# Expanding 1x1 convolution as float32r passes, coordinates' chain in the third tap of the next step

**Profiler page.** How to read it: one execution, slowest core, us unless ns; L and a number is a source line. 1 busy time by engine, 2 the same in 40 slices (tenths; PEclk the granted TensorE clock), 3 DMA queues, 4 the chain that set the end, 5 groups by cost and what they waited for, 6 DMA issues and landing times.

```text
span 2830.1 us, 39439 instructions
## 1 busy us (share of the span) xinstructions
PE 2749.0 (97%) x12960; PEld 1518.7 (54%) x12960; DVE 2276.2 (80%) x5216; ACT 1225.2 (43%) x2466; POOL 1241.1 (44%) x1159
## 2 busy tenths in 40 slices
PE   8969999999999999999999999999999999999998
PEld 3435555555555555555555555555555555555552
DVE  2148888888888888888888888888889888888871
ACT  1124444444444444444444444444444444444442
POOL 2046544444444444444444444444444555555530
PEclk9989999999999999999999999999999999999999
DMA  8679988889888899888889988889988888888861
GB/s 328 227 278 343 328 304 303 325 325 333 305 312 298 321 331 328 313 314 303 306 326 325 332 305 309 299 326 327 332 306 295 303 316 317 314 317 318 316 230 77
DMA packets 263691, 864.38 MB, mean 305 GB/s; under 512 B 31810, under 2 KB 72898, under 8 KB 255168
## 3 DMA queue, kind: packets, MB, share of 16 engines
q0 software_dynamic: 165888, 604.05, 60.0%
q1 hardware_dynamic: 79168, 190.68, 18.7%
q10 hardware_dynamic: 18432, 67.12, 6.0%
HBM read 747.72 MB, written 114.02 MB: 304 GB/s over the span
## 4 chain that ended last, share of the span: by engine, by line
PE 93%; DVE 4%; issue 1%; DMA 1%; ACT 1%; SPq 0%; POOL 0%; DVEq 0%; POOLq 0%; ACTq 0%
PE psR L529 15%; PE psA L416 15%; PE psD L509 9%; PE psV L490 9%; PE psD L510 9%; PE psD L511 9%; PE psR L563 9%; PE psR L580 5%; PE psR L542 4%; PE psA L457 3%; PE psR L586 3%; DVE val L947 2%; DVE y L930 1%; PE psD L457 1%; PE psA L437 1%
## 5 line engine op out<-in xcount | busy, mean ns | idle before, releaser
L379 POOL DMA_INDIRECT corners<-corner_tables,samples_in x1152 | 1226.2, 1064 | 1489.1 <-DVE val L947 1056.8
L947 DVE SCALAR_TENSOR_TENSOR val<-corners,samples_in,val 128x256 f32<-128x256 f32 x3456 | 1417.3, 478 | 30.0 <-ACT val L697 24.6
L711 ACT ACTIVATE valT_hi<-psV 128x512 fp32r<-128x512 f32 x576 | 311.6, 593 | 912.8 <-PE psD L511 691.9
L957 DVE TENSOR_TENSOR valT_lo<-psV,valT_hi 128x512 fp32r<-128x512 f32 x576 | 370.5, 685 | 239.0 <-ACT valT_hi L711 222.2
L697 ACT ACTIVATE val<-corners,samples_in 128x256 f32<-128x256 f32 x1152 | 490.4, 503 | 32.9 <-DMA corners<-corner_tables,samples_in 29.1
L509 PE MATMUL psD<-valT_hi,w_hi 128*128 128x512 f32 x1152 | 483.4, 420 | 0.4 <-DVE valT_lo L957 0.4
L529 PE MATMUL psR<-deformed,w_sb 128*128 128x512 f32 x1024 | 463.3, 595 | 2.4 <-ACT y L739 1.9
L510 PE MATMUL psD<-valT_hi,w_lo 128*128 128x512 f32 x1152 | 455.6, 396 | 0.0
L511 PE MATMUL psD<-valT_lo,w_hi 128*128 128x512 f32 x1152 | 454.8, 395 | 0.0
L416 PE MATMUL psA<-x_sb,w_sb 128*128 128x512 f32 x768 | 356.7, 603 | 7.4 <-DMA x_sb<-in_x 7.4
L490 PEld LDWEIGHTS psV<-const_sb,val 128*128 128x128 f32 x2304 | 260.3, 142 | 187.2 <-issue 111.8
(11 more groups left out here) (72 smaller groups left out, 1441.5 us busy)
## 6 DMA issues: line engine op xcount, KB each, us to landing
y<-in_x SPq DMA_DIRECT2D x132, 512.0 KB, 7.8
out<-y ACTq DMA_DIRECT2D x128, 512.0 KB
x_sb<-in_x SPq DMA_DIRECT2D x48, 1024.0 KB
corner_tables<-x_sb SPq DMA_DIRECT2D x128, 256.0 KB
corners<-corner_tables,samples_in POOLq DMA_INDIRECT x1152
y<-in_x SPq DMA_DIRECT2D x7, 2048.0 KB, 9.7
corner_tables<-corners SPq DMA_DIRECT2D x8, 1139.0 KB, 4.2
samples_dram<-samples SPq DMA_DIRECT2D x32, 90.0 KB
```

Of the source, the lines that this page charges most:

```text
L379: nc.gpsimd.indirect_dma_start(corners[:, slot, :], None, table, bass.IndirectOffsetOnAxis(ap=index[:, TAPS * t + k:TAPS * t + k + 1], axi ...
L711: nc.scalar.activation(valT_hi[:, m, :], psV[m][:], ACT.Copy).then_inc(valT_ready, 1)
L947: nc.vector.scalar_tensor_tensor(acc, corners[:, n % GS, corner * CMID:(corner + 1) * CMID], samples_in[:, bpar, w:w + 1], acc, ALU.mult, ...
L957: nc.vector.tensor_tensor(valT_lo[:, m, :], psV[m][:], valT_hi[:, m, :].bitcast(F32), ALU.subtract).then_inc(valT_rest, 1)
```

**Starting point.**

| | before |
|---|---|
| median of 3 runs | 2840.26 us (2840.18 to 2841.08) |
| the profiled execution, its own time | 2831.85 us |
| its span in the profile | 2830.1 us |
| PE (TensorE matmul) busy | 2749.0 us, 97% |
| DVE (VectorE) busy | 2276.2 us, 80% |
| ACT (ScalarE) busy | 1225.2 us, 43% |
| POOL (GpSimd) busy | 1241.1 us, 44% |
| mean granted TensorE clock | 0.995 of full speed |
| share of PE in the chain that ended last | 93% |
| expanding convolution (L529) in that chain | 15% |

**Reference program.**

```python
# layer 0
out = relu(frozen_bn(conv2d(x, w1), g1, b1, m1, v1))       # 1x1, 1024 -> 256
offset = conv2d(out, w_off, pad=1, bias=b_off)             # 3x3, 256 -> 18
out = deform_conv3x3(out, offset, w2)                      # bilinear samples at 9 taps, 256 -> 256
out = relu(frozen_bn(out, g2, b2, m2, v2))
out = frozen_bn(conv2d(out, w3), g3, b3, m3, v3)           # 1x1, 256 -> 1024
x = relu(out + x)
# layer 1, four groups, m1 and m2 are expanded masks
out = relu(gconv(x * m1, w1, 0)) * m2
out = relu(gconv(out, w2, 1)) * m2
x = relu(gconv(out, w3, 0) + x)
```

**Modification.** The weights `w3` and the activations `deformed` are each split into a high and a low float32r tile, and `conv3` becomes three float32r passes, those on the high activations first. The activations themselves go through two borrowed tiles (`gb` bank 0 and `offs`), with the waits that this needs. `coordinates` is called one step later, beside the third tap. The scratch for dynamic DMA is set to 4096.

```diff
-        w3_sb = sb("w3_sb", [P, MC, CIN])
+        w3_hi = sb("w3_hi", [P, MC, CIN], F32R)
+        w3_lo = sb("w3_lo", [P, MC, CIN], F32R)
-        deformed = sb("deformed", [P, MC, PIX])
+        def_hi = sb("def_hi", [P, MC, PIX], F32R)
+        def_lo = sb("def_lo", [P, MC, PIX], F32R)
+        deformed = [gb[:, 0, :], offs[:]]
...
# weights: w3 joins the pieces of w2 that steps 0 and 1 split
+        second_round = [(*w2_part(16, 18), val_chunks[:, 0:2]),
+                        (*w3_part(0, 6), val_chunks[:, 2:8]),
+                        (*w3_part(6, 8), gb_chunks[:, 0:2])]
...
# TensorE, tap()
                             if k == m == 0 and low > LAG_B:
-                                pe.wait_ge(deformed_ready, 2 * (h - 1) + o + 1)
+                                pe.wait_ge(deformed_full, 2 * (h - 1) + o + 1)
# TensorE, conv3(m)
+                    chunk = slice(m * P, (m + 1) * P)
                     for k in range(MC):
-                        mm = pe.matmul(psR[m % 2][:], w3_sb[:, k, m * P:(m + 1) * P], deformed[:, k, :],
-                                       start=k == 0, stop=k == MC - 1)
+                        pe.matmul(psR[m % 2][:], w3_hi[:, k, chunk], def_hi[:, k, :], start=k == 0, stop=False)
+                        pe.matmul(psR[m % 2][:], w3_lo[:, k, chunk], def_hi[:, k, :], start=False, stop=False)
+                    for k in range(MC):
+                        if m == 0:
+                            pe.wait_ge(deformed_rest, 2 * c + k + 1)
+                        mm = pe.matmul(psR[m % 2][:], w3_hi[:, k, chunk], def_lo[:, k, :], start=False,
+                                       stop=k == MC - 1)
                     mm.then_inc(conv3_done, 1)
# ScalarE, offs_copy()
+                    if low > LAG_B:
+                        act.wait_ge(deformed_rest, 2 * h)
# ScalarE, deformed_relu(o)
                     act.wait_ge(deform_done, 2 * h + o + 1)
+                    if o == 1 and "T" in on:
+                        act.wait_ge(offs_turned, t + 1)
+                    if o == 0 and "E" in on:
+                        act.wait_ge(g3_done, KC * e + KC // 2)
+                    nc.scalar.activation(deformed[o], psD[o][:], ACT.Relu,
+                                         bias=bn_shift[:, 2 + o:3 + o], scale=bn_scale[:, 2 + o:3 + o]
+                                         ).then_inc(deformed_full, 1)
+
+                def deformed_high(o):
+                    if "B" not in on:
+                        return
+                    act.wait_ge(deformed_full, 2 * h + o + 1)
                     if low > LAG_B:
                         act.wait_ge(conv3_done, KC * h)
-                    nc.scalar.activation(deformed[:, o, :], psD[o][:], ACT.Relu,
-                                         bias=bn_shift[:, 2 + o:3 + o], scale=bn_scale[:, 2 + o:3 + o]
-                                         ).then_inc(deformed_ready, 1)
+                    nc.scalar.activation(def_hi[:, o, :], deformed[o], ACT.Copy).then_inc(deformed_ready, 1)
# ScalarE, steps with "A" (without it: deformed_high behind deformed_relu too)
-                    last = each(out_relu, 0, 1, 2, 3, 4) + each(deformed_relu, 0, 1) + each(out_relu, 5, 6, 7)
+                    last = each(out_relu, 0, 1, 2, 3, 4) + each(deformed_relu, 0, 1) + each(deformed_high, 0, 1) + each(
+                        out_relu, 5, 6, 7)
# VectorE, gb_mask(bank)
+                    if "B" in on:
+                        dve.wait_ge(deformed_rest, 2 * h)
# VectorE, new
+                def deformed_low(o):
+                    if "B" not in on:
+                        return
+                    dve.wait_ge(deformed_ready, 2 * h + o + 1)
+                    if low > LAG_B:
+                        dve.wait_ge(conv3_done, KC * h)
+                    nc.vector.tensor_tensor(def_lo[:, o, :], deformed[o], def_hi[:, o, :].bitcast(F32), ALU.subtract
+                                            ).then_inc(deformed_rest, 1)
# VectorE, order (coordinates() now works on block t - 1, with its waits and its columns of row0 and entry0)
-                    beside[2] += c1[2] + c2[2] + c3[2]
+                    beside[2] += c1[2] + c2[2] + c3[2] + [coordinates]
...
-                        out_add, 4, 5) + c3[8] + each(out_add, 6, 7) + [coordinates]
+                        out_add, 4, 5) + c3[8] + each(out_add, 6, 7) + each(deformed_low, 0, 1)
...
-                    beside[2] += c1[2] + each(y_add, 4) + c2[2] + each(y_add, 5) + c3[2]
+                    beside[2] += c1[2] + each(y_add, 4) + c2[2] + each(y_add, 5) + c3[2] + [coordinates]
...
-                    beside[8] += c1[8] + c2[8] + each(valT_low, 8) + c3[8] + [coordinates]
+                    beside[8] += c1[8] + c2[8] + each(valT_low, 8) + c3[8] + each(deformed_low, 0, 1)
...
-    nc = bacc.Bacc("TRN2", target_bir_lowering=False, num_devices=1)
+    nc = bacc.Bacc("TRN2", target_bir_lowering=False, num_devices=1, dynamic_dma_scratch_size=4096)
```

More of the change, by code:

```diff
@@ L122, in build_program @@
         gb = sb("gb", [P, 2, PIX])
+        deformed = [gb[:, 0, :], offs[:]]
         by_chunk = lambda a: a.rearrange("p (n c) -> p n c", c=CMID)
         val_chunks = by_chunk(val.ap().rearrange("p a t c -> p (a t c)"))
[L128 to L133, removed]
-        by_block = lambda a: a.rearrange("p m k c -> p (m k) c")
+        by_block = lambda a: a.rearrange("p m k c -> p (m k) c")
+        by_quarter = lambda a: a.rearrange("p m (n c) -> p (m n) c", c=CMID)
+        w2_part = lambda i, j: (by_block(w2)[:, i:j], by_block(w2_hi[:])[:, i:j], by_block(w2_lo[:])[:, i:j])
+        w3_part = lambda i, j: (by_quarter(w3)[:, i:j], by_quarter(w3_hi[:])[:, i:j], by_quarter(w3_lo[:])[:, i:j])
+        gb_chunks = by_chunk(gb.ap().rearrange("p o x -> p (o x)"))
+        first_round = [(*w2_part(0, 4), by_chunk(x_sb[:, 2:4, :].rearrange("p k x -> p (k x)"))),
+                       (*w2_part(4, 12), val_chunks),
+                       (*w2_part(12, 16), gb_chunks)]
+        second_round = [(*w2_part(16, 18), val_chunks[:, 0:2]),
+                        (*w3_part(0, 6), val_chunks[:, 2:8]),
+                        (*w3_part(6, 8), gb_chunks[:, 0:2])]
+        N_SPLIT = 2 * len(first_round + second_round)
         psA = [ctx.enter_context(nc.psum_tensor(f"psA{i}", [P, 512], F32)) for i in range(2)]
@@ L191, in build_program @@
         deform_done = sem("deform_done")
+        deformed_full = sem("deformed_full")
         deformed_ready = sem("deformed_ready")
+        deformed_rest = sem("deformed_rest")
         y_in = [sem(f"y_in{i}") for i in range(4)]
@@ L291, in step @@
                     if low == 0:
-                        for i, j, piece in first_round:
-                            sp.dma_start(piece, by_block(w2)[:, i:j]).then_inc(staged, 16)
-                        for w_sb, w in ((w3_sb, w3), (gw1_sb, gw1), (gw2_sb, gw2), (gw3_sb, gw3)):
+                        for w, _, _, piece in first_round:
+                            sp.dma_start(piece, w).then_inc(staged, 16)
+                        for w_sb, w in ((gw1_sb, gw1), (gw2_sb, gw2), (gw3_sb, gw3)):
                             sp.dma_start(w_sb[:], w).then_inc(weights_in, 16)
@@ L305, in step @@
                         sp.wait_ge(weights_split, 2 * len(first_round))
-                        for i, j, piece in second_round:
-                            sp.dma_start(piece, by_block(w2)[:, i:j]).then_inc(staged, 16)
+                        for w, _, _, piece in second_round:
+                            sp.dma_start(piece, w).then_inc(staged, 16)
                     if low == LAG_B:
@@ L446, in offconv @@
                         if low == 1:
-                            pe.wait_ge(weights_in, 16 * 5)
+                            pe.wait_ge(weights_in, 16 * 4)
                         pe.wait_ge(mid_halo, N_HALO * s + 2 if "A" in on else N_HALO * NB + 1)
@@ L768, in step @@
                     }
-                    last = each(deformed_relu, 0, 1) + each(out_relu, 6, 7)
+                    last = each(deformed_relu, 0, 1) + each(deformed_high, 0, 1) + each(out_relu, 6, 7)
                 for k in range(TAPS):
@@ L809, in link @@
                     if wait:
-                        dve.wait_ge(coord, N_CRD * t + coord_done[0])
+                        dve.wait_ge(coord, N_CRD * (t - 1) + coord_done[0])
                 v = nc.vector
@@ L822, in positions @@
                         dve.wait_ge(ga_steps, N_D * c + D_MASKED)
-                    link(v.tensor_reduce(pos[0], ps, axis=mybir.AxisListType.X, op=ALU.add), wait=False)
-                    assert coord_done[0] == CRD_PSUM_READ
+                    v.tensor_reduce(pos[0], ps, axis=mybir.AxisListType.X, op=ALU.add).then_inc(coord, 1)
                 def coordinates():
-                    if "T" not in on:
+                    if "after T" not in on:
                         return
                     yx = lambda a, i: a.rearrange("p t (k two) -> p two t k", two=2)[:, i]
```

(22 more changed lines are left out.)

**Estimate beforehand.** The prediction took TensorE to bound the kernel. From 2840 us it took 81 for the cheaper passes and added 11 (10 for late VectorE work, 1 for splitting the third weights): 2770 us, range 2757 to 2802.

**Outcome.** Run time stayed within half a per cent, down by 0.43%.

| | before | changed |
|---|---|---|
| median | 2840.18 us (2838.16 to 2841.08) | 2827.15 us (2826.14 to 2829.66) |
| ratio, with its 95% interval | | 0.9957 (0.9943 to 0.9972) |
| the profiled execution, its own time | 2831.85 us | 2827.15 us |
| its span in the profile | 2830.1 us | 2825.0 us |
| TensorE busy | 2749.0 us | 2699.7 us |

The kernel is 13 us faster; 70 us were forecast.

The account below looks back on a forecast made before the run.

Parts of the forecast that it names:

- the saving of 81 us: Expanding convolution on TensorE: three float32r passes for two float32 records, 0.159 us less a matmul, times 512.
- a float32 matmul of 512 columns costs 0.858 us and three float32r passes 0.699: Expanding convolution on TensorE: two float32 records of 0.429 us each, against three passes starting every 0.233 us.
- on the path that sets the end: TensorE, busy 896 of 900 us in the steady stretch, sets the time, so all 81 us come off.
- VectorE gets about 1.3 us more a step: VectorE subtracts the low part, about 1.3 us a block; its share rises from 86% to about 91%.
- the low parts of the activations stand ready before the expanding convolution starts: Low parts from VectorE stand at about 1249.9, the convolution starts at 1250.5 and wants them a microsecond later still.
- bears it: Third tap, where the chain of coordinates goes: the heavy first convolution beside it on TensorE covers the moved VectorE work.
- An allowance of 10 us for VectorE being late now and then: VectorE or a gather following it is sometimes late, most in the last ten steps; estimated 10 us taken off the gain.
- An allowance of 1 us for splitting the third weights: At the start of the kernel, splitting the third weights costs 1 us.
- the smaller scratch for dynamic DMA might make the gathers late: Fewer gathers under way, TensorE waits longer in each of 32 steps, about 2920 us; slower by over 0.2%: chance 0.10.

**Why the prediction was wrong.**

**The main cause.** The change took 2.5 us of work a step from TensorE, which spent most of it waiting for VectorE instead. TensorE had been busy for 896 of 900 us, but VectorE, at 777, stood right behind it in some taps, and its work there is in a fixed order. With the split alone, the chain of coordinates left where it was, the kernel took 2836.6 us against 2839.6 for the kernel before: the saving of 81 us was gone but for 3. With the change as made it took 2827.15. With nothing altered but the order on VectorE (and the place of one small store) it came down to 2786.45, 0.9822 of the kernel before it: of about 81 us saved by the passes some 50.

**Where each part went.** A step with all stages should have fallen from 83.7 to 81.2 us and fell to 83.0.
- 1.2 us of it was lost in the fifth tap, at the last two chunks of the expanding convolution. The chain of coordinates, 2.6 us on VectorE, was put into the third tap, ahead of the two sums that free the PSUM banks for these chunks. Put two taps later, it gave steps of 81.9 us and 2807.3 us.
- The other 0.6 us was lost in the first two taps, where VectorE idled 0.69 us in front of a sum although corners were ready behind it, and TensorE then waited 0.49 us for the low part of the first tap. With one group of four corner sums ahead of that sum, on top of the other move, the quickest steps took 81.1 us and the kernel 2797.1.
- The last steps, with no first convolution to hide behind, took 73.2 us, no less than the 72.9 to 73.2 of before, though the same 2.5 us had been saved: VectorE idled 4.1 us ahead of the subtractions until ScalarE had the high part, and then was late for two taps. Those subtractions placed in the next step gave 71.6 us a step, and 9 us for the kernel (0.9926 against 0.9957 of the kernel before).
- The second of these last steps took 77.7 us instead of 72.9. The chain of coordinates runs in its third tap, in which VectorE had no idle time; TensorE waited 2.5 us for the next low part, and the tap took 10.8 us, against 6.7 in the steps behind it. With the chain back in its old place, at the end of the step ahead, the third tap took 6.9 us, but the first took 11.3 instead of 8.3, and the step 76.1. So the chain cost this step 4.4 us in the one place and 2.9 in the other; no run put it elsewhere in these steps.

**Step by step.**
- That a float32 matmul of 512 columns costs 0.858 us and three float32r passes 0.699: right. Passes started every 0.233 us after the change too, and the steps of 81.1 us show the full 2.5 us. The Trainium skill, in "FP8 and Floating Point Precision", section TensorE Precision Notes, says that true float32 makes four passes through the array. The trace comes near that: 0.858 over 0.233 is 3.7.
- That the whole saving lies "on the path that sets the end": wrong, and the step that failed. It was read off the busy shares. They don't say how far VectorE is behind in each tap. The chain of waits of before was 93% TensorE, but VectorE came just in time: the low part of the first tap was finished after 14 us in which VectorE had no idle gap but 0.24 us inside the chain of coordinates, and its first half was ready 0.14 us before TensorE wanted it.
- That VectorE gets about 1.3 us more a step: right in size; its busy time rose by 36 us over 32 blocks, 1.1 us each. Its share came to 88% instead of 91%, as the steps did not shrink.
- That the low parts of the activations stand ready before the expanding convolution starts: right, in the stretch looked at the second was done at about 1245.4 and the convolution started between 1245.7 and 1246.2.
- That the third tap "bears it", since TensorE has the heavy first convolution there: wrong. The 2.6 us were 1.3 us more than the idle time that VectorE had before the next low part, and the rest came due one tap later, at the sums that the expanding convolution waits for.
- An allowance of 10 us for VectorE being late now and then: the mechanism was named, and mis-sized by a factor of seven. 23 steps lost 1.8 us each, 41 us, and the last steps lost all of their 23 us and some 5 more: 69 us.
- An allowance of 1 us for splitting the third weights: the first steps, in which they are split, took 14.6 and 19.2 us in both kernels, so the trace shows no cost.
- That the smaller scratch for dynamic DMA might make the gathers late, which was given as the strongest way to a slower kernel: the kernel before with that one setting took 2840.06 us, ratio 1.0004. By itself it does nothing here.

The Trainium skill, in "Perfetto Trace Analysis", section Identifying the Most-Contended Engine, says that the busy share of matmuls is no good measure of how near TensorE is to its limit. The trace bears that out: in the steady stretch of 900 us the idle time of TensorE rose from 3.5 to 16 us, by 12.5, while the steps had lost 1.8 us each, an estimated 19.5 us in 900, which the reordered kernel got back in its quickest steps.

**What stays open.** Of the 81 us some 30 have not come back in the kernel with all three changes of order. Its full steps vary from 81.1 to 82.9 us, with the load of `x_sb` in the chain of waits for 3% of the span. The last steps hold more than half of the 30: the first of them takes 80.0 us, no less than the 78.5 of before, the second 76.0 instead of 72.9, and the others 71.6, so that only 1.3 of their 2.5 us came back. No run separated these. Nor was the place of the small store changed by itself.

**What to carry to other kernels.**

A saving on the busiest engine was worth only as much as the engine behind it could follow, tap by tap. Before pricing it, follow the second engine's program order through the stretch that shrinks, and count its idle gaps there: where it had none here, the saving stopped. Work moved in VectorE's fixed order was paid not where it was put but at the next result that TensorE waited for, so it belongs behind the last such result and ahead of a known idle gap.

**What the runs showed of the hardware that was not expected.**

- A scratch for dynamic DMA of 4096 in place of the default changed neither the time (ratio 1.0004, 0.9995 to 1.0014) nor the mean gather (1062 against 1064 ns) of 1152 gathers.
- With the split, the mean span of a gather's issue on GpSimd rose from 1064 to 1140 ns, and 64 instead of 16 of them took over 1.5 us. It did so with the chain of coordinates in either place (1133 and 1140). What lengthens them was not tested. It cost no time that the runs could show: GpSimd waited 967 us for VectorE to free its buffers, and the quickest kernel, with all three changes of order, had the longest mean, 1180 ns.
